# The attention product in three fp32r products of high and low parts, with v's convolution half a pair further ahead

**Profile.** How to read it: one execution, slowest core, us unless ns; L and a number is a source line. 1 busy time by engine, 2 the same in 40 slices (tenths; PEclk the granted TensorE clock), 3 DMA queues, 4 the chain that set the end, 5 groups by cost and what they waited for, 6 DMA issues and landing times. The chain is left out here.

```text
span 3087.9 us, 32182 instructions; the slowest of 8 cores (3063.2 to 3087.9 us)
## 1 busy us (share of the span) xinstructions
PE 2532.9 (82%) x7876; PEld 1137.6 (37%) x7876; DVE 2570.5 (83%) x2731; ACT 2365.8 (77%) x3304; POOL 2216.6 (72%) x1534
## 2 busy tenths in 40 slices
PE   6999998389999977998885887877788777777868
PEld 3455444235555542222211222333123444444322
DVE  5899998688888714897885999999799999999968
ACT  5999999257777745886766889888788899999833
POOL 5899998245555535776755676899669999999943
PEclk9999999589999987997867999999899988899989
DMA  3222221233434324563435550001721333332247
GB/s 106 67 77 77 77 73 51 66 102 107 120 107 120 93 66 108 160 184 115 126 102 90 89 65 27 14 15 25 203 70 48 82 88 85 90 89 63 73 126 216
DMA packets 205895, 282.84 MB, mean 92 GB/s; under 512 B 46784, under 2 KB 94848, under 8 KB 203440
## 3 DMA queue, kind: packets, MB, share of 16 engines
q1 hardware_dynamic: 205712, 280.78, 34.7%
HBM read 173.89 MB, written 106.82 MB: 91 GB/s over the span
## 5 line engine op out<-in xcount | busy, mean ns | idle before, releaser
L2245 POOL TENSOR_TENSOR d_hc<-d_h,d_hc 128x512 f32<-128x512 f32 (+2 forms) x384 | 624.8, 1630 | 143.1 <-DVE d_h L2308 108.4
L2308 DVE TENSOR_TENSOR_SCAN d_h<-d_da,d_h,d_b_ps 128x512 f32<-128x512 f32 x495 | 611.4, 1267 | 12.6 <-issue 5.8
L2521 PE MATMUL d_y_ps<-d_hc,d_ident 128*128 128x256 f32 (+1 forms) x1280 | 489.5, 508 | 72.1 <-POOL d_hc L2245 71.4
L2376 ACT ACTIVATE d_da<-d_dt,d_zero,d_a 128x512 f32<-128x512 f32 x512 | 383.8, 807 | 0.4
L302 POOL TENSOR_TENSOR a_qk<-a_qk,a_prod 128x512 f32<-128x512 f32 x264 | 336.2, 1273 | 50.5 <-ACT a_prod L533 31.2
L2290 DVE TENSOR_TENSOR d_b_ps<-d_b_ps,d_du 128x1024 f32<-128x1024 f32 (+1 forms) x272 | 312.0, 1147 | 31.3 <-POOL d_du L2220 17.7
L2521 PEld LDWEIGHTS d_y_ps<-d_hc,d_ident 128*128 128x128 f32 x1280 | 243.1, 204 | 226.7 <-issue 129.2
L352 DVE SCALAR_TENSOR_TENSOR a_acc_ps<-a_raw,a_wdw,a_acc_ps 128x512 f32<-128x512 f32 x462 | 309.5, 745 | 0.0
L647 PE MATMUL a_qkv_ps<-a_x,a_wqkv 96*128 96x512 f32 (+1 forms) x640 | 305.8, 602 | 0.1
L2387 ACT COPY d_hc<-d_c_ps 128x512 f32<-128x512 f32 (+2 forms) x320 | 240.0, 750 | 77.1 <-PE d_c_ps L2481 75.1
L2220 POOL TENSOR_TENSOR d_du<-d_dt,d_u 128x512 f32<-128x512 f32 x176 | 248.7, 1413 | 57.7 <-ACT d_dt L2366 36.0
(11 more groups left out here) (255 smaller groups left out, 5597.2 us busy)
## 6 DMA issues: line engine op xcount, KB each, us to landing
d_bt<-dts_turned SPq DMA_DIRECT2D x64, 512.0 KB, 5.0
a_x_in<-in_x SPq DMA_DIRECT2D x32, 384.0 KB, 3.5
x<-a_x SPq DMA_DIRECT2D x32, 384.0 KB, 3.0
v<-a_v_raw SPq DMA_DIRECT2D x32, 384.0 KB, 4.0
b_x<-x SPq DMA_DIRECT2D x32, 384.0 KB, 5.2
x<-b_x SPq DMA_DIRECT2D x32, 384.0 KB, 3.1
y<-b_y SPq DMA_DIRECT2D x32, 384.0 KB, 3.3
c_y<-y SPq DMA_DIRECT2D x32, 384.0 KB
```

The lines of the kernel that those rows point to most:

```text
L2245: nc.gpsimd.tensor_tensor(c, states, c, ALU.mult).then_inc(hc_ready, 1)
L2308: nc.vector.tensor_tensor_scan(x.run(h[x.p][:, n]), x.run(da_of(x, n)), x.run(bt_of(x)[:, n - x.by_dve] if by_pool else b_ps[:, n]), initi ...
L2376: nc.scalar.activation(da_of(x, n), dt[x.n % DT_DEPTH][:], ACT.Exp, scale=a[:, x.tile, o:o + 1], bias=zero[:, 0:1]).then_inc(da_ready, 1)
L2521: last = nc.tensor.matmul(out, ident[:], hc_of(x)[:, state], start=(state == 0 and not (x.o and x.columns)), stop=(state == STATES - 1))
```

**Starting point.**

| what | value |
|---|---|
| time before, median of 3 runs | 3084.76 us (3082.04 to 3246.36) |
| the profiled execution's own time | 3089.67 us |
| span of its slowest core (all cores 3063.2 to 3087.9) | 3087.9 us |
| busy share of the span: PE, DVE, ACT, POOL | 82%, 83%, 77%, 72% |
| busy in 900 to 1000 us (stage b): PE, DVE, ACT, POOL | 100%, 83%, 71%, 57% |
| granted TensorE clock in 900 to 1000 us | 1.00 |
| products of mt with v, first and last start | 617.0 us, 1094.3 us |
| start of the mean product in two steps in a row | 900.86 us, 916.20 us |
| mean length on DVE, 700 to 1080 us: a tap of v_lo, of v_hi, centering, normalize, half an x2 add, copy of gate taps | 1.278, 0.745, 1.217, 1.209, 0.740, 0.683 us |
| mean length of a split on POOL: 96x1024, 128x512 | 2.376 us, 1.269 us |
| idle before the x2 add on DVE, 700 to 1080 us | 27.0 us over 48 operations |

**Reference program.**

```python
qkv = conv2d(conv2d(x1, w_qkv), w_dw, padding=1, groups=3 * c)
q, k, v = jnp.split(qkv, 3, axis=1)
...
attn = jnp.einsum('bhcn,bhdn->bhcd', q, k) * temp
attn = conv2d(attn, w_head, padding=1)
attn = jax.nn.softmax(attn, axis=-1)
out = jnp.einsum('bhcd,bhdn->bhcn', attn, v).reshape(b, c, h, w)
out = conv2d(out, w_proj)
x2 = x1 + out
y = layernorm(x3, g2, b2)
y = jax.nn.gelu(y @ w_fc1.T + b_fc1, approximate=False)
y = y @ w_fc2.T + b_fc2
y = jax.nn.gelu(y, approximate=False)
```

**Change tried.** In stage b, the matrix mt and the convolved v are each split into a high part (fp32r) and the rest (low part, fp32r), and the product becomes high x high + high x low + low x high. ScalarE makes the high parts (`round_v`, `round_mt`), GpSimd the low parts (`split_v_low`, `split_mt_low`). The 64-lane part of mt is held twice, each time padded with zeros to 128 lanes, so that the v_hi product uses all 128 partitions. The fp32 v has one buffer in place of two; its parts have two. On VectorE the convolution stands half a pair (one step) earlier, and the first half of pair 1 is done ahead of the first step. Allocations of the new buffers and semaphores and the memset of the padding are left out below.

```diff
@@ -961,7 +970,26 @@
                 nc.gpsimd.tensor_tensor(hid_low[k.p][:, t], hid[k.p][:, t], hid_high[k.p][:, t].bitcast(FP32),
                                         ALU.subtract).then_inc(h_split, 1)
 
+            def split_v_low(m):
+
+                pool.wait_ge(v_rounded, 2 * m + 2)
+                if m >= 2:
+                    pool.wait_ge(o_ready, 2 * m - 2)
+                nc.gpsimd.tensor_tensor(v_lo_low[m % 2][:], v_lo[0][:], v_lo_high[m % 2][:].bitcast(FP32),
+                                        ALU.subtract).then_inc(v_split, 1)
+                nc.gpsimd.tensor_tensor(v_hi_low[m % 2][:], v_hi[0][:], v_hi_high[m % 2][:].bitcast(FP32),
+                                        ALU.subtract).then_inc(v_split, 1)
+
+            def split_mt_low():
+                pool.wait_ge(mt_rounded, 1)
+                for i, mt in enumerate((mt_lo, mt_hi[0], mt_hi[1])):
+                    last = nc.gpsimd.tensor_tensor(mt_parts[1][i][:], mt[:], mt_parts[0][i][:].bitcast(FP32), ALU.subtract)
+                last.then_inc(mt_split, 1)
+
             def step(k):
+                if k.is_first:
+                    split_v_low(0)
+                    split_mt_low()
                 if k.back(1).is_real:
                     sum_squares(k.back(1))
                 for t in range(2):
...
@@ -973,6 +1001,8 @@
                     split_hid_low(k.back(2), 2)
                 if k.back(1).is_real:
                     split_xg_low(k.back(1))
+                if k.q % 2 and k.q // 2 + 1 < CHUNKS // 2:
+                    split_v_low(k.q // 2 + 1)
 
             turns(pool, step)
 
...
@@ -1036,8 +1066,8 @@
                         dve.wait_ge(raw_loaded[m % 2], (m // 2 + 1) * RAW_DMAS * DMA)
                         ins = nc.vector.tensor_scalar(acc[:], window, w, None, ALU.mult)
                     else:
-                        if t == 8 and m >= 2:
-                            dve.wait_ge(o_ready, 2 * m - 2)
+                        if t == 8 and m >= 1:
+                            dve.wait_ge(v_split, 2 * m)
                         ins = nc.vector.scalar_tensor_tensor(v[m % 2][:] if t == 8 else acc[:], window, w,
                                                              acc[:], ALU.mult, ALU.add)
                     ins.then_inc(conv_seq, 1)
...
@@ -1049,9 +1079,10 @@
                 nc.vector.tensor_copy(taps[k.p][:], taps_ps).then_inc(taps_copied, 1)
 
             def step(k):
-                ahead, half = k.q // 2 + 1, k.q % 2 * (VTAPS // 2)
+                ahead, half = (k.q + 1) // 2 + 1, (k.q + 1) % 2 * (VTAPS // 2)
                 if k.is_first:
                     conv(0, 0, VTAPS)
+                    conv(1, 0, VTAPS // 2)
                 if k.back(5).is_real:
                     copy_taps(k.back(5))
                 if k.back(1).is_real:
...
@@ -1108,8 +1139,27 @@
                 act.wait_ge(y_ready, k.q * 2 + h + 1)
                 nc.scalar.activation(y[k.p][:, h], y_ps[h], ACT.Gelu, bias=b2[:, h:h + 1]).then_inc(y_gelu, 1)
 
+            def round_v(m):
+
+                act.wait_ge(conv_seq, (m + 1) * VTAPS)
+                if m >= 2:
+                    act.wait_ge(o_ready, 2 * m - 2)
+                nc.scalar.copy(v_lo_high[m % 2][:], v_lo[0][:]).then_inc(v_rounded, 1)
+                nc.scalar.copy(v_hi_high[m % 2][:], v_hi[0][:]).then_inc(v_rounded, 1)
+
+            def round_mt():
+                act.wait_ge(mt_loaded, MT_DMAS * DMA)
+                for i, mt in enumerate((mt_lo, mt_hi[0], mt_hi[1])):
+                    last = nc.scalar.copy(mt_parts[0][i][:], mt[:])
+                last.then_inc(mt_rounded, 1)
+
             def step(k):
                 late, old, now = k.back(3), k.back(2), k.back(1)
+                if k.is_first:
+                    round_v(0)
+                    round_mt()
+                if k.q % 2 and k.q // 2 + 1 < CHUNKS // 2:
+                    round_v(k.q // 2 + 1)
                 if now.is_real:
                     square(now)
                 if late.is_real:
...
@@ -1176,14 +1226,16 @@
 
                 m, g = divmod(k.q, 2)
                 if o == 0:
-                    pe.wait_ge(mt_loaded, MT_DMAS * DMA)
-                    pe.wait_ge(conv_seq, (m + 1) * VTAPS)
+                    pe.wait_ge(mt_split, 1)
+                    pe.wait_ge(v_split, 2 * m + 2)
                     pe.wait_ge(x2_ready, k.q)
-                to, lanes = slice(P * o, P * o + P), slice(HI * g, HI * (g + 1))
-                nc.tensor.matmul(o_ps[:, o], mt_lo[:, to], v_lo[m % 2][:, g * ROWS:(g + 1) * ROWS].rearrange("p r w -> p (r w)"),
-                                 start=True, stop=False)
-                last = nc.tensor.matmul(o_ps[:, o], mt_hi[lanes, to], v_hi[m % 2][lanes].rearrange("p r w -> p (r w)"),
-                                        start=False, stop=True)
+                to = slice(P * o, P * o + P)
+                rows = slice(g * ROWS, (g + 1) * ROWS)
+                for n, (w, lo, hi) in enumerate(((0, v_lo_high, v_hi_high), (0, v_lo_low, v_hi_low), (1, v_lo_high, v_hi_high))):
+                    nc.tensor.matmul(o_ps[:, o], mt_parts[w][0][:, to], lo[m % 2][:, rows].rearrange("p r w -> p (r w)"),
+                                     start=(n == 0), stop=False)
+                    last = nc.tensor.matmul(o_ps[:, o], mt_parts[w][1 + g][:, to], hi[m % 2][:].rearrange("p r w -> p (r w)"),
+                                            start=False, stop=(n == 2))
                 if o == 1:
                     last.then_inc(o_ready, 1)
 
```

More of the change, by code:

```diff
@@ L749, in attention_and_mlp @@
         mt_lo = sb("mt_lo", [LO, C])
-        mt_hi = sb("mt_hi", [2 * HI, C])
+        mt_hi = [sb(f"mt_hi{g}", [2 * HI, C]) for g in range(2)]
         x1 = [sb(f"x1{p}", [P, 2, NPX]) for p in range(2)]
@@ L754, in attention_and_mlp @@
         raw_hi = [sb(f"raw_hi{p}", [2 * HI, ROWS + 2, WW + 2]) for p in range(2)]
-        v_lo = [sb(f"v_lo{p}", [LO, 2 * ROWS, WW]) for p in range(2)]
-        v_hi = [sb(f"v_hi{p}", [2 * HI, ROWS, WW]) for p in range(2)]
+        mt_parts = [[sb(f"mt_{part}{i}", [LO, C], FP32R) for i in range(3)] for part in ("high", "low")]
+        v_lo = [sb(f"v_lo{p}", [LO, 2 * ROWS, WW]) for p in range(1)] * 2
+        v_hi = [sb(f"v_hi{p}", [2 * HI, ROWS, WW]) for p in range(1)] * 2
+        v_lo_high, v_lo_low = ([sb(f"v_lo_{part}{p}", [LO, 2 * ROWS, WW], FP32R) for p in range(2)] for part in ("high", "low"))
+        v_hi_high, v_hi_low = ([sb(f"v_hi_{part}{p}", [2 * HI, ROWS, WW], FP32R) for p in range(2)] for part in ("high", "low"))
         x2 = [sb(f"x2{p}", [P, 2, NPX]) for p in range(2)]
@@ L814, in attention_and_mlp @@
         taps_copied = sem("taps_copied")
+        mt_rounded = sem("mt_rounded")
+        mt_split = sem("mt_split")
+        v_rounded = sem("v_rounded")
+        v_split = sem("v_split")
         loads = [(ln_gb, d["ln2_gb"]), (ln1_gb, d["ln1_gb"]), (w1, d["w1"]), (b1, d["b1"]), (w2, d["w2"]), (b2, d["b2"]), (wsa[:, :, 0:9], d["wsa"]), (wv, d["wv"])]
@@ L902, in _ @@
             for g in range(2):
-                sp.dma_start(mt_hi[HI * g:HI * (g + 1)], high[LO - P:P]).then_inc(mt_loaded, DMA)
+                sp.dma_start(mt_hi[g][HI * g:HI * (g + 1)], high[LO - P:P]).then_inc(mt_loaded, DMA)
             load_x1(0, waits=False)
@@ L929, in _ @@
             nc.gpsimd.memset(wsa[:], 0.0)
+            for g in range(2):
+                nc.gpsimd.memset(mt_hi[g][:], 0.0)
             nc.gpsimd.memset(mean_w[:], 1.0 / C)
```

**Predicted.** The prediction took VectorE's wait for raw rows in odd steps to outweigh TensorE's gain: +45 us over 14 pairs, +9 at the start, -4 at the ends, -2 small gains, sum +48. Forecast 3133 us, range 3090 to 3170.

**After the run.** Run time went up by 4.8%.

The changed kernel takes 3233.48 us as the median of 4 runs, against 3085.81 us before. The ratio is 1.0481 (95% interval 1.0462 to 1.05): 148 us slower. Ratios here are of undisturbed runs; a median may hold a run in which one die had a lower clock.

What follows compares the result with a forecast made beforehand.

Steps and rivals of the forecast that it cites:

- TensorE sets the pace before: Steady attention stage: TensorE was claimed to set the pace, 32 steps of 15.34 us.
- six fp32r products save 1.05 us a step over the fp32 ones: TensorE's attention product: six fp32r products at about 1.45 us replace 1.97 us per half; 33 us in all.
- the load of raw rows lengthens the odd step: VectorE's first convolution tap in each odd step waits 5.2 us for raw rows; x2 to x2 takes 20.0 us.
- the even step, with no load to wait for, goes by VectorE's order alone and takes 13.9 us: VectorE's work in even steps: 4.4 us, eight taps (8.1) and the add (1.4) make 13.9 us.
- The estimate of the split itself: GpSimd's new split, about 3.8 us, delays the even step's sum of squares some 1.4 us, mostly inside the 13.9.
- The clock: Attention stage: if TensorE's gaps lower its clock, the time passes 3146 us.
- The start: VectorE, ahead of the first step: nine added taps cost 9 us.
- the kernel is not slower if the raw rows land sooner: Raw-row load: landing some 5 us sooner leaves TensorE's gain less the split's delay and the start, about 3080 us.

**Why the prediction was wrong.**

The main cause of the 148 us is an order of work that made TensorE and VectorE wait in turn, not the new products. GpSimd's split of v for the coming pair of chunks stood at the end of the odd step, behind the split of xg, and TensorE's first attention product (mt times v) of the next step needs it: 5 us of idle TensorE per pair, 78.3 us in all. With only that split moved ahead in GpSimd's order the kernel was 1.67% slower than before in place of 4.81%, 97 us back. With the raw rows (v before the convolution) also loaded one step sooner it was 0.56% faster than before (3068.59 us), with every part of the change still in it.

Point by point:

- That TensorE sets the pace before, and six fp32r products save 1.05 us a step over the fp32 ones: held. Where the waits are gone, a step is 14.49 us in place of 15.34 (forecast 14.3). From the mean or variance product to the first fc2 product behind it, two stretches in each step, TensorE needs 1.17 us less (2.32 + 2.26 in place of 2.91 + 2.84); 0.4 us of that goes into a wait for ScalarE's y ahead of the gate taps.
- That the load of raw rows lengthens the odd step: held. Forecast 20.0 us from x2 to x2 with a wait of 5.2; measured 19.85 with 5.34 in one step, and 19.6 as a mean. The closeness is partly luck: the first tap came 11.1 us behind the end of the add (10.5 forecast), and the add started 7.4 us behind that tap (8.1 forecast).
- That the even step, with no load to wait for, goes by VectorE's order alone and takes 13.9 us: this step failed. It was 21.1 us, 20.8 as a mean. I had gone along VectorE's order, where nothing waits, and priced the new split only as a delay of the sum of squares behind it on GpSimd. The split has a second reader: the diff puts `wait_ge(v_split, 2 * m + 2)` ahead of the attention product, which is the first big piece of TensorE's even step. The split ended 8.4 us after x2 was ready, and the rest of TensorE's step then had to follow. The estimate of the split itself was good (3.8 forecast, 2.35 + 1.26 measured). VectorE's order was read rightly too: in the kernel before with only the convolution moved and TensorE's gap filled, where there is no split of v and the clock is full, the even step took 13.7 to 14.2 us.
- The clock, which the prediction named as a risk that takes the time past 3146 us but left out of the sum: it is a term in its own right. In the kernel before with only the convolution moved, gaps of 1.6 to 4.5 us put TensorE at 1.2 GHz in 12 of 13 pairs, in one of them after a gap of 1.9 us for about 10 us. Filling the gap with idle products took that kernel from 3.38% to 1.57% over before, 56 us by the timed ratios and 40 by the traces. In the changed kernel the same trick gave 26 us of the 148.
- The start, 9 us for the nine taps ahead of the first step: near. The first x2 add starts 6.8 us later in the trace.
- That the kernel is not slower if the raw rows land sooner: it looked at the right wait, but that was not enough. With the rows loaded a step sooner and nothing else done, the kernel was still 3.4% slower, because the odd step fell to 14.5 us and the even one grew to 23.

So the direction was right. The size was off by a factor of three (48 forecast, 148 measured), and the time lay 63 us above the range. What was missing is about 7 us in each of 15 even steps. With TensorE's gaps filled and its clock at full, the even step still took 18.9 us, 5 more than forecast, which is what the wait for the split adds; the other 2 us are the clock.

**What to carry to other kernels.**

When work is added for another engine's operand, list every instruction that waits for it, and set the earliest of them against the place of the work in its engine's fixed order. Here the product wanted it first, and the sum of squares came only later. When an engine's work is moved ahead, move the loads that feed it by as much. And price a gap on TensorE as more than its own length: with the convolution moved alone a gap of 1.9 us made the even step 18.3 us long, and with the clock at full it took about 13.8.

**What the runs showed of the hardware.**

- A gap of 1.9 us ahead of the mean product was enough for the granted clock to go from 1.00 to 0.50, and it was back only after 10 us of work at half speed. In another round of the same loop a gap of 2.4 us left it at 1.00, so the length of the gap alone does not tell it here.
- The order of the parts within one loop decided the granted clock: 0.84 from 900 to 1000 us in the changed kernel, 1.00 with the split and the load moved. The Trainium skill's "TensorE: Matmul & The Clock Gate", section "Loop structure matters more than you think", has the loop nest decide whether the products stay at the fast clock. These runs agree, and here the waits of TensorE were on GpSimd's results.
- Products of weights that nobody reads held the granted clock at 1.00 through gaps that were 3.3 and 5.1 us long without them.
- Repairs of two waits in one loop did not add: 44 us and 97 us alone, 166 us together.
